# Token means and variances of two parts of x taken by VectorE from tiles with tokens on partitions

### What is the reference?

```python
xn = layernorm(x, eps=1e-5)                        # x: [4, 4096, 2048]
# s: a complex diagonal recurrence over the tokens, d_state 256
Bu = einsum('btd,nd->btn', xn, gamma * B)          # real and imaginary
H[t] = A * H[t-1] + Bu[t]
s = Re(H @ C.T) + D * xn
# g: a routed block, ff = 5632
h1 = rmsnorm(xn, norm1_w);  v = h1 @ wv + bv;  h = xn + v @ wo
h2 = rmsnorm(h, norm2_w)
mlp = (silu(h2 @ w_gate) * (h2 @ w_up)) @ w_down
g = silu(where(sigmoid(xn @ w_router + b_router) > 0.5, h + mlp, xn))
return x + s * g
```

### Which lines change?

Two statistics no longer come from matmuls with ones. The host passes x a second time with tokens as rows (`xTok` for the core's second half, `xNBTok` for the neighbour's), the kernel loads it as tiles of 128 tokens by 1024 features, and VectorE takes each tile's sums (`bn_stats`, then `bn_aggr`). The results of a token lie on one partition; they are stored as rows to DRAM and loaded again, broadcast to all partitions. For the neighbour this runs in gate/up steps 1 to 10, with 0 to 5 tiles a step. The first half's statistics stay matmuls. At the start, the second half's tiles are loaded after ring tiles 3 and 4 have landed; `c_sum` stands behind the first unit of its tile, and the units of the first p3 use seven PSUM banks in turn.

```diff
-STARTS = [3, 6, 9, 12, 14, 16, 19, 21]
+STARTS = [5, 8, 10, 12, 14, 16, 19, 21]
...
 def unit_bank(u):
-    if u < 7:
-        return [0, 1, 2, 3, 6, 4, 5][u]
-    return [0, 1, 2, 3, 6][(u - 7) % 5] if u < 32 else (u - 32) % 6
+    return [0, 1, 2, 3, 6, 4, 5][u % 7] if u < 32 else (u - 32) % 6
...
+NB_TILES = [0, 3, 3, 3, 4, 1, 2, 5, 3, 3, 5]
+def nb_tiles(j):
+    return range(sum(NB_TILES[:j]), sum(NB_TILES[:j + 1]))
...
 # TensorE
-        def nb_sums(c):
...
-                E.matmul(ps[6][:, :], ones_bf[:, :], buf[:, k * L:(k + 1) * L], start=k == 0, stop=k == NK - 1)
...
-                mm = E.matmul(ps[7][:, :], ones_bf[:, :], sqr[k % 8], start=k == 0, stop=k == NK - 1)
...
-                if s == 0:
-                    if e == 2:
-                        E.wait_ge(m_rdy, 1)
-                    E.wait_ge(c_rd, e)
-                    c_sum(e, wt)
+                if s == 0 and e == 2:
+                    E.wait_ge(m_rdy, 1)
                 for q in range(2):
...
-                if s == 0 and e >= 4:
-                    for t in st_tiles(e - 1):
-                        if t == 0:
-                            E.wait_ge(p_ev, 7)
-                        square_sum(NK + t, 4, t == 0, False)
+                    if s == 0 and q == 0:
+                        if e >= 4:
+                            E.wait_ge(c_rd, e)
+                        c_sum(e, wt)
...
-                if s == 0 and d == 0:
-                    square_sum(2 * NK - 2, 4, False, False)
-                    square_sum(2 * NK - 1, 4, False, True)
-                    E.wait_ge(p_ev, 32)
-                    x_sum(1)
...
-                    nb_sums(STARTS.index(j))
...
 # VectorE
+        def token_sums(out, tile):
+            E.bn_stats(out[:, 0:6], tile[:, 0:512])
+            return E.bn_stats(out[:, 6:12], tile[:, 512:1024])
...
                     for t in st_tiles(e):
                         E.wait_ge(xl_in[t % 6], 16 * (t // 6 + 1))
-                        if t == 0:
-                            E.tensor_copy(accS, xl[0]).then_inc(st_acc, 1)
-                        else:
-                            E.tensor_tensor(accS, accS, xl[t % 6], AL.add).then_inc(st_acc, 1)
+                        token_sums(st1[:, 12 * t:12 * t + 12], xl[t % 6]).then_inc(st_acc, 1)
...
+                for n in nb_tiles(j) if s == 0 else []:
+                    E.wait_ge(nbt_in[n % 2], 16 * (n // 2 + 1))
+                    token_sums(nbst[:, 12 * n:12 * n + 12], nbt[n % 2]).then_inc(nb_acc, 1)
+                    if n % 8 == 7:
+                        nb_var_of(n // 8)
                 if s == 0 and j in STARTS:
                     u_out(STARTS.index(j), 0)
...
 # SyncE
+        E.wait_ge(w_in[3], 16)
         for n in range(2):
             xl_load(n)
...
+        E.wait_ge(w_in[4], 16)
         for n in range(2, NK + 6):
             xl_load(n)
...
+        E.wait_ge(p_mm, 128)
+        for n in range(8 * NCH):
+            if n >= 2:
+                E.wait_ge(nb_acc, n - 1)
+            E.dma_start(out=nbt[n % 2], in_=xNBTok[n // 8 * L:(n // 8 + 1) * L, :].rearrange(
+                "(p j) d -> p j d", j=4)[:, n % 8 // 2, n % 2 * 1024:(n % 2 + 1) * 1024]).then_inc(nbt_in[n % 2], 16)
...
 # GpSimd
-                E.wait_ge(x0_in[4 * w - 1], 16)
+                E.wait_ge(x0_in[[7, 11, 14][w - 2]], 16)
...
-                if used == w_p5(0, 0):
+                if used == w_p5(0, 1):
                     chunk_load(0)
-                if used == w_p5(0, 2):
+                if used == w_p5(0, 4):
                     chunk_load(1)
```

More of the change, by code:

```diff
@@ L87, in dve_casts @@
     return len([t for t in DVE_CAST if t <= k])
[L90 to L94, removed]
 def gu_pair(s, n):
@@ L113, in hsq_no, with st_tiles @@
 def hsq_no(s, d):
-    return 32 + NK * s + d
+    return NK + NK * s + d
+def st_tiles(e):
+    return [] if e < 3 or e > 12 else [e - 3] if e < 7 else [2 * e - 10, 2 * e - 9]
+NB_TILES = [0, 3, 3, 3, 4, 1, 2, 5, 3, 3, 5]
+def nb_tiles(j):
+    return range(sum(NB_TILES[:j]), sum(NB_TILES[:j + 1]))
 R_START = 24
 def u_units(c):
-    return 3 * c if c < NCH else 3 * NCH + 2 * (c - NCH)
+    return 2 * c
 def build_nc():
@@ L130, in build_nc @@
     xNB = nc.dram_tensor("xNB", [D, T], F32, kind="ExternalInput")
+    xTok = nc.dram_tensor("xTok", [TS, D], F32, kind="ExternalInput")
+    xNBTok = nc.dram_tensor("xNBTok", [T, D], F32, kind="ExternalInput")
     wst = nc.dram_tensor("wst", [NWT, 128, 2048], F32, kind="ExternalInput")
@@ L139, in build_nc @@
     hsp = nc.dram_tensor("hspill", [D, T], F32)
-    rowsp = nc.dram_tensor("rowspill", [2, TS], F32)
+    rowsp = nc.dram_tensor("rowspill", [3, TS], F32)
+    nbrow = nc.dram_tensor("nbrow", [2 * NCH, L], F32)
     m_bc = nc.alloc_sbuf_tensor("m_bc", [128, T], F32)
@@ L156, in build_nc @@
     sw_t = nc.alloc_sbuf_tensor("sw_t", [128, 16], F32)
-    w1n = tm.ap().bitcast(BF16)[:, 112:112 + 2 * NK]
-    cpair, negc = tm[:, 24:26], tm[:, 0:NK]
     arena = nc.alloc_sbuf_tensor("arena", [128, 164 * 256], F32)
@@ L187, in build_nc @@
     ring = [arB(144 + 4 * i, 2048) for i in range(NR)]
+    w1n = arB(109, 2 * NK)
+    cpair, negc = tm[:, 16:18], tm[:, 0:NK]
     rms2 = [rr1_bc[:, s * TS:(s + 1) * TS] for s in range(NSUB)]
@@ L200, in build_nc @@
     xc = [arB(120, NK * L), arB(96, NK * L)]
-    sqr = [arB(24 + i, L) for i in range(8)]
+    nbt = [arF(24, 1024), arF(28, 1024)]
+    nbst = arF(22, 12 * 32)
+    nbtm = [tm[:, 8 * c:8 * c + 8] for c in range(NCH)]
+    st1, mv1 = arF(104, 12 * NK), arF(108, 16)
     nbm, nbr = arF(136, L), arF(138, L)
@@ L275, in build_nc @@
     bs_ev = sem("bs_ev")
-    nsq_rdy = sem("nsq_rdy")
-    nsq_mm = sem("nsq_mm")
+    nbt_in = [sem("nbt_in0"), sem("nbt_in1")]
+    nb_acc = sem("nb_acc")
+    nrow_out = sem("nrow_out")
+    nb_in = sem("nb_in")
+    nb_free = sem("nb_free")
     u_mm = sem("u_mm")
@@ L322, in square_sum, with x_sum @@
             mm.then_inc(hsq_mm, 1)
-        def x_sum(s):
-            E.wait_ge(acc_rdy, s + 1)
+        def x_sum():
+            E.wait_ge(acc_rdy, 1)
             for q in range(2):
@@ L333, in u_pair @@
             buf = xc[xc_buf[c]]
-            E.wait_ge(u_ev, u_units(c) + (1 if c < NCH else 0) + pr)
+            E.wait_ge(u_ev, u_units(c) + pr)
             for i in range(2):
@@ L341, in u_pair @@
                                   start=k == 0, stop=k == NK - 1)
-            mm.then_inc(u_mm, 1)
-        def nb_sums(c):
[L346 to L350, removed]
-                E.matmul(ps[6][:, :], ones_bf[:, :], buf[:, k * L:(k + 1) * L], start=k == 0, stop=k == NK - 1)
-            for k in range(NK):
-                E.wait_ge(nsq_rdy, NK * c + k + 1)
-                mm = E.matmul(ps[7][:, :], ones_bf[:, :], sqr[k % 8], start=k == 0, stop=k == NK - 1)
-                if k < NK - 1:
-                    mm.then_inc(nsq_mm, 1)
             mm.then_inc(u_mm, 1)
@@ L392, in tensor @@
         E.wait_ge(c_rd, 2)
-        x_sum(0)
+        x_sum()
         for s in range(NSUB):
@@ L427, in tensor @@
                     u = 64 * s + 32 + 2 * d + q
-                    if s == 0 and d == 2:
-                        E.wait_ge(row_cp, 1)
-                    else:
-                        E.wait_ge(p_ev, unit_ahead(u) + 1)
+                    E.wait_ge(p_ev, unit_ahead(u) + 1)
                     for e in range(NK):
@@ L437, in tensor @@
                     mm.then_inc(p_mm, 1)
-                if s == 0 and d == 0:
-                    square_sum(2 * NK - 2, 4, False, False)
-                    square_sum(2 * NK - 1, 4, False, True)
-                    E.wait_ge(p_ev, 32)
-                    x_sum(1)
                 if d >= 2:
                     if d == 2 and s == 0:
-                        E.wait_ge(m_rdy, 2)
+                        E.wait_ge(p_ev, 32)
                     elif d == 2:
@@ L478, in tensor @@
                     b_sums()
-                if s == 0 and j in STARTS[:NCH]:
-                    if j == STARTS[0]:
-                        E.wait_ge(bs_ev, 1)
-                    nb_sums(STARTS.index(j))
+                if s == 0 and j == STARTS[0]:
+                    E.wait_ge(bs_ev, 1)
                 if s == 0 and j - 1 in STARTS:
@@ L564, in decay_part, with mean_of_first @@
                 E.drain()
-        def mean_of(s):
+        def mean_of_first():
             for q in range(2):
-                cc = s * TS + q * 512
-                E.wait_ge(sm_mm, 2 * s + q + 1)
+                cc = q * 512
+                E.wait_ge(sm_mm, q + 1)
                 mm = E.tensor_single_scalar(m_bc[:, cc:cc + 512], ps[6 + q][:, :], INV_D, AL.mult)
@@ L599, in c_read @@
         def c_read(e):
-            E.wait_ge(c_mm, max(e + 1, 2))
+            E.wait_ge(c_mm, 2 if e < 2 else max(e + 1, 4))
             E.tensor_copy(cpair, ps[7][:, 2 * e:2 * e + 2]).then_inc(c_rd, 1)
@@ L605, in c_read @@
             E.drain()
-        M, Q = tm[:, 0:8], tm[:, 8:16]
```

(123 more changed lines are left out.)

### What does the profiler show before the change?

One profiled execution on the slowest core, in us unless ns is written; L12 is line 12 of the kernel. 1 busy time (PEld: TensorE's weight loads), 2 busy tenths in 40 slices (PEclk: granted clock), 3 DMA queues, 4 the chain that ended last, 5 costly groups with the idle time before them and its releaser, 6 DMA issues.

```text
span 2577.4 us, 30769 instructions; the slowest of 8 cores (2563.7 to 2577.4 us)
## 1 busy us (share of the span) xinstructions
PE 2519.0 (98%) x11858; PEld 1139.5 (44%) x11858; DVE 1029.1 (40%) x1588; ACT 386.2 (15%) x531; POOL 203.0 (8%) x373
## 2 busy tenths in 40 slices
PE   5899999999999999999999999999999999999998
PEld 2344444444444444444444444444444444444443
DVE  4666577534444566222235554200100100144444
ACT  4333333122221000000001110000000000000000
POOL 0000000010000010000000000000000000000000
PEclk9899999999999999999999999999999999999999
DMA  9579878896554455667568877644444444377773
GB/s 234 123 159 224 192 156 172 180 165 97 84 84 70 74 88 107 149 148 160 121 135 186 196 182 151 130 79 74 77 79 74 77 79 74 68 153 152 152 154 98
DMA packets 104015, 332.37 MB, mean 129 GB/s; under 512 B 11328, under 2 KB 27712, under 8 KB 103744
## 3 DMA queue, kind: packets, MB, share of 16 engines
q0 software_dynamic: 65424, 195.06, 45.6%
q1 hardware_dynamic: 34992, 122.76, 15.6%
q10 hardware_dynamic: 3456, 12.58, 1.8%
HBM read 491.83 MB, written 33.56 MB: 204 GB/s over the span
## 4 chain that ended last, share of the span: by engine, by line
PE 93%; DMA 3%; DVE 1%; DVEq 1%; ACT 1%; SPq 1%; issue 0%; POOL 0%; ACTq 0%; POOLq 0%
PE ps L526 24%; PE ps L503 23%; PE ps L470 22%; PE ps L435 9%; PE ps L413 7%; PE ps L340 4%; DMA arena<-xT 2%; PE ps L534 2%; PE ps L320 1%; DMA arena<-wst 1%; SPq L1229 1%; PE ps L351 1%; ACT arena L1088 0%; PE ps L354 0%; DVEq L603 0%
## 5 line engine op out<-in xcount | busy, mean ns | idle before, releaser
L503 PE MATMUL ps<-arena 128*128 128x512 bf16 x2816 | 623.5, 380 | 1.8 <-DMA arena<-wst 1.8
L470 PE MATMUL ps<-arena 128*128 128x512 bf16 x2816 | 622.1, 379 | 0.0
L526 PE MATMUL ps<-arena 128*128 128x512 bf16 x2816 | 618.2, 379 | 0.0
L932 DVE TENSOR_TENSOR arena<-arena,ps 128x512 bf16<-128x512 f32 x176 | 120.7, 687 | 827.9 <-PE ps L503 819.7
L503 PEld LDWEIGHTS ps<-arena 128*128 128x128 bf16 x2816 | 276.0, 98 | 334.5 <-issue 4.9
L526 PEld LDWEIGHTS ps<-arena 128*128 128x128 bf16 x2816 | 275.5, 98 | 332.2
L470 PEld LDWEIGHTS ps<-arena 128*128 128x128 bf16 x2816 | 275.3, 98 | 332.5
L1354 POOL DMA_DIRECT2D arena<-wst x336 | 178.7, 532 | 2226.2 <-PE ps L470 569.8
L1153 ACT ACTIVATE arena<-ps 128x512 f32<-128x512 f32 x176 | 105.1, 598 | 1109.9 <-PE ps L470 1109.8
L413 PE MATMUL ps<-arena 128*128 128x512 bf16 x960 | 213.3, 383 | 0.8 <-ACT arena L1055 0.8
L413 PEld LDWEIGHTS ps<-arena 128*128 128x128 bf16 x960 | 93.6, 99 | 113.4 <-issue 5.5
(11 more groups left out here) (179 smaller groups left out, 1244.1 us busy)
## 6 DMA issues: line engine op xcount, KB each, us to landing
arena<-wst POOLq DMA_DIRECT2D x336, 512.0 KB, 5.4
arena<-xT SPq DMA_DIRECT2D x136, 512.0 KB, 6.6
hspill<-arena SPq DMA_DIRECT2D x32, 512.0 KB, 10.7
arena<-hspill SPq DMA_DIRECT2D x32, 512.0 KB, 5.4
out<-arena SPq DMA_DIRECT2D x32, 512.0 KB, 3.6
arena<-xNB POOLq DMA_DIRECT2D x16, 512.0 KB, 12.5
arena<-xT POOLq DMA_DIRECT2D x16, 512.0 KB, 11.9
rr_bc<-hspill ACTq DMA_DIRECT2D x16, 512.0 KB, 6.9
```

The lines of the kernel that those rows point to most:

```text
L470: mm = E.matmul(ps[bank][:, :], wg[:, k * 128:(k + 1) * 128], h2_pl[k][:, q * 512:(q + 1) * 512], start=k == 0, stop=k == NK - 1)
L503: mm = E.matmul(ps[bank][:, :], wu[:, k * 128:(k + 1) * 128], h2_pl[k][:, q * 512:(q + 1) * 512], start=k == 0, stop=k == NK - 1)
L526: mm = E.matmul(ps[b0 + q][:, :], wd[:, i * 128:(i + 1) * 128], ff_pl[j][:, q * 512:(q + 1) * 512], start=j == 0, stop=j == FFC - 1)
L932: E.tensor_tensor(ff_pl[j][:, q * 512:(q + 1) * 512], t5[q], ps[2 * gu_pair(s, 2 * j + q) + 1][:, :], AL.mult).then_inc(ff_rdy, 1)
```

### What were the times without the change?

| | |
|---|---|
| time, median of 3 | 2582.65 us (2580.99 to 2585.83) |
| the profiled execution's own time, its span | 2578.99 us, 2577.4 us |
| spans of the cores | 2563.7 to 2577.4 us |
| mean granted TensorE clock of the cores | 0.994 to 0.996 |
| busy: TensorE, VectorE, ScalarE, GpSimd | 98%, 40%, 15%, 8% |
| chain of work that ended last | PE 93%, DMA 3%, others 1% or less each |
| DMA moved | 332.37 MB, mean 129 GB/s |

### What happened to the run time?

About level: a run takes 0.42% less time than it did.

| | before | after |
|---|---|---|
| time, median | 2582.65 us | 2570.99 us (2569.72 to 2572.46) |
| ratio to before, 95% interval | | 0.9958 [0.9939, 0.9977] |
| the profiled execution's own time, its span | 2578.99, 2577.4 us | 2570.35, 2568.8 us |
| granted TensorE clock, mean of the slowest core | 0.995 | 0.988 |

The kernel became 0.4% faster, 12 us by these medians, where 2530 us, 53 us less, was forecast; the time lies above the stated range.

The account below looks back on a forecast made before the run. TensorE, busy 98% of the span, was taken to bound the kernel: 2582.65 - 47.2 - 11 + 6 gives 2530 us, 2517 to 2546 us 8 times in 10; faster by over 0.2% 0.94, within 0.2% 0.03, slower 0.03.

Parts of the forecast that it names:

- What leaves TensorE, 47.2 us: TensorE's stream: 32 square-sum matmuls 9.7 us, the neighbour's sums 14.5 + 18.2 us with 2.9 us idle, half of x_sum 1.9 us.
- TensorE's early wait for VectorE's read of a weight sum (c_read), 11 us: Near 60 us: of 13.1 us TensorE waits for c_read, 11 us expected to go, the weight sum now behind the first unit.
- The allowance of 6 us for new waits in the gate/up stage: Gate/up stage: 6 us of new waits; five-tile steps tightest, two buffers and 6.6 us landings holding VectorE some 13 us.
- The engine time of the added bytes, 55 us: Gate/up stage: 32 neighbour tiles, 16.8 MB more on the SyncE queue, 55 us of all DMA engines within eleven steps.
- The rival, every tile paying its landing in sequence, 2585 us: Gate/up stage: 32 x 6.6 = 211 us against some 150 us of steps eats the gain; no separate chance given.

### Why was the prediction right in direction and wrong in size?

The main cause of the outcome: VectorE, which works in program order, waited 94.4 us for the neighbour's token tiles to land, two in flight at a time, and TensorE waited 37.9 us for VectorE. With only two of the 32 tiles loaded and every VectorE sum kept, the kernel took 2519.3 us in place of 2571.0, so the loads cost 52 us. With all tiles loaded but not waited for it took 2528.9 us, so 42 of those 52 us hang on the wait.

**What leaves TensorE, 47.2 us: right.** On core 3, with two tiles loaded, the first half of the gate/up stage takes 731.3 us (505.6 to 1236.9), against 765.7 before: 34.4 us less, where 35.6 us were forecast for the neighbour's sums and the idle time before them. The second half's sums of squares gave 9.0 us (38.8 to 29.8), its sums of x 1.9 us.

**TensorE's early wait for VectorE's read of a weight sum (c_read), 11 us: right.** It fell from 13.1 to 2.4 us. Together with the sums of the second half the forecast makes 22.6 us up to the gate/up stage, and that stage begins 22.5 us earlier on core 3 (20.2 to 27.5 us on the eight cores). With two tiles loaded the kernel was 61 us faster than before, where the two gains together were forecast at 58.2 us. The rest was not taken apart; the granted clock, which the forecast left out, was 0.998 on the slowest core in place of 0.995.

**The allowance of 6 us for new waits in the gate/up stage: wrong, 52 us, and this is the step that failed.** It priced one step of five tiles alone: two already there, the other three landing 6.6 us after their issue, VectorE held some 13 us, about its slack. The slowest core shows that VectorE began gate/up step 7, one of those with five tiles, with the second tile not yet landed and was held from 644 to 672 us. The landing of 6.6 us was the median of another stream, the loads of x, over the whole span; these loads took 10.1 us. Spread evenly, three or four tiles a step, the kernel took 2575.8 us, no better, so no tight steps were at fault: VectorE took the 32 tiles from 535.9 to 748.7 us, on average 6.9 us from one to the next. Three tiles a step need some 20 us at that pace, where a step of gate/up products alone has 14.

**The engine time of the added bytes, 55 us: about right.** It was taken at the SyncE queue's mean rate. That queue's time on core 3 was 412.5 us with two tiles loaded (16.4% of 2515.4) and 477.8 us with all (18.6% of 2568.8): 65 us for 15.7 MB, and 40 to 68 us on the eight cores, where the rate gives 52. The forecast named the stretch in which it falls, but kept the landing of 6.6 us there. The windows of 60 us show the stretch, before on core 1 and after on core 3, the slowest of each (span, PE, PEld, DVE, ACT and POOL busy, clock, DMA share, GB/s):

```profile
560.00:620.00 60.00, 57.46 (x313) 26.17 (x312) 15.27 (x23) 15.19 (x25) 5.65 (x9) 0.97 0.80 125
620.00:680.00 60.00, 59.28 (x273) 26.40 (x271) 27.96 (x41) 15.20 (x25) 6.19 (x10) 1.00 0.53 82
```

```profile
560.00:620.00 60.00, 57.21 (x256) 25.54 (x257) 22.59 (x41) 6.25 (x9) 6.18 (x10) 0.94 1.03 197
620.00:680.00 60.00, 50.72 (x226) 22.11 (x224) 26.57 (x49) 5.06 (x7) 6.19 (x10) 0.94 0.95 175
```

The DMA engines are full, or nearly, to 680 us (shares of 1.03 and 0.95), and GpSimd's loads land later too: on core 3 the neighbour's chunks for the recurrence landed 21.1 us after issue, in place of 12.7 before and 13.0 with two tiles loaded. The Trainium skill, "DMA: Bandwidth & Descriptors", section "Issuing engines are not separate DMA queues", says that transfers issued by the scalar, sync or gpsimd engine run on the same 16 DMA engines and interleave; the longer landings on GpSimd's queue agree.

**The rival, every tile paying its landing in sequence, 2585 us: nearer than the forecast.** It set 211 us for the tiles against 150 us of steps, 60 us more. VectorE waited before 20 of the 32 tiles, up to 11.3 us each; the tiles took 213 us (535.9 to 748.7), against 160 us with two tiles loaded (535.0 to 694.5), 53 us more, about the 52 us by which the stage was longer. The pace of 211 us came out by luck: it stood for landings of 6.6 us one after the other, and the tiles took 10.1 us, the median, with two in flight.

**More buffers help, and show the limit behind.** With six tile buffers in place of two the kernel took 2541.2 us: TensorE's wait for VectorE fell to 1.6 to 7.9 us on the eight cores, from 31.8 to 44.7, but its wait for weights rose to 12.0 to 19.2 us, from 1.1 to 5.3. The Trainium skill, "DMA: Bandwidth & Descriptors", section "Rules for kernel authors", advises to issue a transfer early and wait late; here that took 30 us off and also moved part of the wait to another stream.

What the 52 us are made of on core 3: 36.9 us of waits on VectorE (37.9 less the 1.0 that stay with two tiles loaded), 5.3 us for weights, and 9.2 us of slower matmuls behind the waits, worked out below: 51.4 us, against 52.3 us by which the stage is longer than with two tiles. What makes up all of the 10 us of traffic without a wait was not taken apart beyond the 2.3 to 7.5 us of waits for weights.

### What carries over to other kernels?

Work taken off the bounding engine pays only if its replacement's data arrives in time: price new loads by the landing time and the DMA share of the stretch where they run, not by a median of the whole span, and ask which in-order engine stands behind them. Where an engine that also frees PSUM banks or buffers must read streamed tiles, look at prefetch depth before the number of tiles a step: here six buffers in place of two took 30 us off, an even spread of the tiles nothing. What one stream gains in a full stretch another may lose.

### What was not expected of the hardware?

After each of its long waits in the gate/up stage TensorE started again below its full granted clock. Behind a wait of 9.36 us for VectorE 32 matmuls took 9.97 us in place of 7.07, behind one of 21.21 us 9.54 us, behind one of 5.25 us for weights 9.17 us; behind one of 7.27 us 16 took 5.36 in place of 3.61. Together that is 9.2 us, which the forecast left out. The window from 740 to 760 us, which ends the longest wait:

```profile
740.00:760.00 20.00, 6.81 (x21) 2.62 (x22) 11.40 (x23) 3.86 (x5) 0.00 (x0) 0.54 0.36 94
```

In shorter windows the granted clock was 0.50 from 740 to 756 us, the lower of TensorE's two levels (1.2 GHz), through the end of the wait and the first matmuls, which started at 753.2 us; from 760 us it was 1.00, the higher one (2.4 GHz).

A queue's engine time is no measure of what other loads cost it: the casting queue moved 195.06 MB in every run, and on core 3 it took 1176 us of engine time before, 1197 us after the change, and 1233 us with 30 of the tile loads left out.
